# Masked running sums over transposed edges, in place of products with one-hot matrices, in a two-layer graph kernel

## The chip, the core and the metric

The kernel runs on one core of a Trainium2 chip. The core has five engines with queues of their own: PE (TensorE, matrix products), DVE (VectorE), ACT (ScalarE), POOL (GpSimd) and SP (SyncE, which here only issues transfers). Each works through its instructions in the order in which they are written and stops at the first one whose semaphores aren't there yet. The metric is the time of one execution on the device, in microseconds (us), lower is better; 0.2% of it is 2.5 us.

## What is computed

N = 50,000 nodes with D = 128 features, E = 12,500 edges sorted by destination, all float32. Two layers, each with a layer norm and a ReLU ahead:

```python
def _L0_gnn_ref(h, e_ij, src, dst, W1, b1, W2, b2, gamma, beta):
    neigh = jax.ops.segment_sum(h[src], dst, num_segments=N)
    u_edge = jax.ops.segment_sum(e_ij, dst, num_segments=N)
    u = neigh + u_edge
    hid = jax.nn.relu(u @ W1 + b1)
    out = hid @ W2 + b2 + h
    ...
    return normed * gamma + beta
...
def _L1_gnn_ref(nodes, edge_index, edge_features, mw1, mb1, uw1, ub1, uw2, ub2):
    msg_in = jnp.concatenate([nodes[src], edge_features], axis=1)
    messages = jax.nn.silu(msg_in @ mw1 + mb1)
    aggregated = jax.ops.segment_sum(messages, dst, num_segments=nodes.shape[0])
    upd_in = jnp.concatenate([nodes, aggregated], axis=1)
    updated = jax.nn.silu(upd_in @ uw1 + ub1) @ uw2 + ub2
    return nodes + updated
...
h = jnp.maximum(_layernorm(x, axis=-1), 0.0)
x = x + _L0_gnn_ref(h, edge_attr_128, src, dst, ...)
h = jnp.maximum(_layernorm(x, axis=-1), 0.0)
x = x + _L1_gnn_ref(h, edge_index, edge_attr_128, ...)
```

Both `segment_sum` over the destinations are what the change is about.

## The kernel before

Rows go in **groups** of 896 (7 tiles of 128 rows, `G` = 7, `GR` = 896), a partition holding 7 rows. There are 56 groups of nodes (kind DENSE), 14 groups of edges by their source node (SRC) and the same 14 by their destination (DST). `plan` lines up 84 groups: SRC and DENSE in turn (groups 0 to 27), four DENSE, DST and DENSE in turn (32 to 59), then DENSE alone. Every engine runs the same `step` once per **tick** s, and at tick s works on several groups at once, each at another stage of its way: the rows of group s get their first statistics on DVE; group s-2 gets its layer-0 contribution; group s-4 its residual `Z`; group s-5 is transposed on PE; group s-6 goes through the last product; group s-8 is stored. An engine's ticks don't coincide in time with another's: ACT's tick s waits for the chain of small DVE instructions (L1191 to L1204, `minus_mean_rstd`) in DVE's tick s+1. Most ticks lie in hardware loops of four ticks (`Fori`), the others are written out.

A DENSE group q takes this way through the engines, which the prediction follows: ACT writes `h1` (L1007, tick q+4); PE transposes it (L1095, tick q+5); DVE copies that to SBUF as `h1T` (L1290, **at the end** of tick q+6); PE multiplies by `UW` (L1127, tick q+5); ACT applies silu (L990, tick q+5); PE's tick q+6 does a bias (L404), `h` times the identity (L1082), and the product with `silu` (L1086); DVE adds `x` and writes `y` (L1283, tick q+7).

A SRC group q: POOL gathers rows of x (L842); ACT normalizes (L928, tick q); PE transposes the edge features `e_in` (L1104, tick q) and ACT copies them (L965); PE's tick q+1 multiplies them by `MW` (L1137), **behind** L1086 in its order; ACT copies that result (L971) and SP stores it for the messages; DVE's tick q+2 adds `v = h + e` (L1229), which SP stores (`v_scratch`).

A DST group q has the sums. SP loads a window of `v` with one neighbouring row of tiles and the keys in a row; DVE compares them with the keys in columns, 8 comparisons a group (L388, helper `equal_tiles`, tick q-2); PE multiplies 14 times a group, tile by tile, with those one-hot matrices (L395 and L397, helper `neighbour_sums`, tick q-2), which leaves the sums transposed; ACT copies them as `uT` (L948); four products with `W1` (L1044), four ReLUs (L941) and the products with `W2` (L1057) follow, and DVE adds (L1232). POOL adds `x1 + h1` (L851) for the last stage.

Messages (14 steps from tick 64, beside DENSE groups 62 on) gather `h1` of the source, transpose it (L1115), multiply (L1149, L1153), silu (L1018) and store. Updates (14 steps) begin at tick 87 (`UPD0`): the same comparisons and 14 products, a transposition of `h1` (L534) with a copy on DVE (L457), two products (L513, L514), silu (L487), the last product (L505), an addition (L476) and 7 scatters to the output on POOL (L553), which wait once for all stores of `y`.

## Time and profile before

| | us |
|---|---|
| median of 3 runs | 1237.07 (1236.74 to 1237.85) |
| the profiled execution's own time | 1235.22 |
| its span in the trace | 1233.4 |
| DVE busy | 1052.3 (85%) |
| PE busy | 904.6 (73%) |
| ACT busy | 877.6 (71%) |
| POOL busy | 768.3 (62%) |

The span is read from its first instruction to its last; 1.8 us of the execution lie outside it. Busy shares are averages over stages that differ. The stages are told apart by the starts of DVE's `x_beta` addition (L1238), which stands once in every tick: SRC ticks until 341 us, DST ticks from 352 to 718 us, messages from 818 us, the last group's tick at 1014.5 us, then the drain and the updates until the end.

### The profile page before, as it was taken

The numbers are of one execution on the slowest core, as the hardware profiler recorded it, in microseconds if no ns is written. First come the engines' busy times: TensorE is split into PE (matmuls) and PEld (weight loads), VectorE is DVE, ScalarE is ACT, GpSimd is POOL, SyncE is SP. The second block draws the span as 40 slices with busy tenths as digits, with TensorE's granted clock in tenths as the row PEclk, the third lists the DMA queues.
The fourth block names the chain that finished last, engine by engine and source line by source line (L and its number), as shares of the span: only waits on it lengthen the run. The fifth ranks groups of instructions, "written<-read, shape, count | busy, mean of one in ns | idle before, by whom it ended". The sixth has DMA issues, their size and how long they took to land. (4 is left out here: it accounts for less than half of the span.)

```text
span 1233.4 us, 18083 instructions
## 1 busy us (share of the span) xinstructions
PE 904.6 (73%) x4673; PEld 623.6 (51%) x4673; DVE 1052.3 (85%) x2831; ACT 877.6 (71%) x1976; POOL 768.3 (62%) x809
## 2 busy tenths in 40 slices
PE   1315654667658998899888985478988877999990
PEld 1213343344435665666656662236656644677770
DVE  4599899999998889999999999999999999444430
ACT  0468778888878778887888887889999977321210
POOL 5878888888437756888788751187777100047775
PEclk9956677676768999999999996679999989999995
DMA  4465465454443223443334322455666313467730
GB/s 138 65 120 129 110 165 147 134 175 140 124 165 112 86 78 121 145 165 107 111 113 144 133 82 105 142 174 178 202 197 226 129 60 114 162 231 233 244 125 31
DMA packets 72489, 171.52 MB, mean 139 GB/s; under 512 B 19635, under 2 KB 26315, under 8 KB 72418
## 3 DMA queue, kind: packets, MB, share of 16 engines
q1 hardware_dynamic: 53602, 151.21, 38.8%
q0 software_dynamic: 18816, 19.51, 6.4%
q8 instruction: 27, 0.44, 0.1%
q14 instruction: 44, 0.36, 0.1%
HBM read 105.95 MB, written 71.03 MB: 143 GB/s over the span
## 5 line engine op out<-in xcount | busy, mean ns | idle before, releaser
L928 ACT ACTIVATE work<-x_in,minus_mean_rstd,rstd 128x128 f32<-128x128 f32 x588 | 235.1, 481 | 114.7 <-DVE minus_mean_rstd L1204 114.6
L842 POOL DMA_INDIRECT x_in<-in_x,gather_index x196 | 234.4, 1196 | 60.2 <-issue 59.0
L1007 ACT ACTIVATE h<-x,minus_mean_rstd,rstd 128x128 f32<-128x128 f32 x588 | 234.6, 483 | 0.0
L955 ACT ACTIVATE work<-work,minus_mean_rstd,rstd 128x128 f32<-128x128 f32 x588 | 234.3, 481 | 0.0
L1127 PE MATMUL ps<-h1T,UW 128*128 128x512 f32 x224 | 124.8, 690 | 79.9 <-DVE h1T L1290 79.9
L275 DVE BATCH_NORM_STATS2 stats<-x_in 128x6 f32<-128x256 f32 x336 | 141.3, 424 | 22.4 <-DMA x_in<-in_x,gather_index 22.1
L1095 PE MATMUL ps<-ident,h 128*128 128x128 f32 x392 | 64.7, 315 | 109.9 <-ACT h L1007 109.6
L881 POOL DMA_INDIRECT map_value<-slot_of_node_scratch,map_index x98 | 123.7, 1262 | 28.8 <-issue 28.8
L275 DVE BATCH_NORM_STATS2 stats<-work 128x6 f32<-128x256 f32 x336 | 140.5, 419 | 0.0
L865 POOL DMA_INDIRECT slot_of_node_scratch<-map_value,map_index x98 | 122.2, 1247 | 27.8 <-issue 27.3
L1044 PE MATMUL ps<-uT,W 128*128 128x512 f32 x224 | 99.9, 569 | 36.6 <-ACT hidden L941 28.0
L275 DVE BATCH_NORM_STATS2 stats<-x 128x6 f32<-128x256 f32 x336 | 119.4, 418 | 2.9
L1082 PE MATMUL ps<-h,ident 128*128 128x512 f32 x224 | 116.6, 650 | 0.0
L1127 PEld LDWEIGHTS ps<-h1T,UW 128*128 128x128 f32 x224 | 47.4, 229 | 133.0 <-DVE h1T L1290 92.9
L553 POOL DMA_INDIRECT out<-msg_h,gather_index x98 | 96.8, 988 | 28.0 <-issue 26.5
L1086 PEld LDWEIGHTS ps<-UW,silu 128*128 128x128 f32 x784 | 104.5, 205 | 18.6 <-issue 6.7
L1095 PEld LDWEIGHTS ps<-ident,h 128*128 128x128 f32 x392 | 52.6, 163 | 114.0 <-ACT h L1007 91.7
L1086 PE MATMUL ps<-UW,silu 128*128 128x128 f32 x784 | 103.1, 286 | 0.0
L1057 PE MATMUL ps<-W,hidden 128*128 128x128 f32 x784 | 93.5, 277 | 0.0
L1057 PEld LDWEIGHTS ps<-W,hidden 128*128 128x128 f32 x784 | 89.7, 192 | 5.2 <-issue 5.2
L990 ACT ACTIVATE silu<-ps,UB 128x896 f32<-128x896 f32 x56 | 56.2, 1004 | 48.6 <-PE ps L1127 40.2
L1238 DVE TENSOR_TENSOR x_beta<-x_in,beta_row 128x896 f32<-128x896 f32 x84 | 90.8, 1081 | 0.0
...
## 6 DMA issues: line engine op xcount, KB each, us to landing
...
```

What stands on the lines that cost most here:

```text
L275: return dve.bn_stats(st[:, which, 2 * j:2 * j + 2, :].rearrange("p t k -> p (t k)"), paired(rows, j))
L842: pool.indirect_dma_start(out=X[(s + 3) % 4][:, u, :], out_offset=None, in_=x, in_offset=bass.IndirectOffsetOnAxis(ap=IX[n % 2][:, u:u + 1 ...
L865: pool.indirect_dma_start(out=slot_d, out_offset=bass.IndirectOffsetOnAxis(ap=MX[n % 2][:, u:u + 1], axis=0), in_=MV[n % 2][:, u:u + 1], i ...
L881: pool.indirect_dma_start(out=MV[n % 2][:, u:u + 1], out_offset=None, in_=slot_d, in_offset=bass.IndirectOffsetOnAxis(ap=MX[n % 2][:, u:u ...
L928: ins = act.activation(W[s % 4][:, u, :], X[s % 4][:, u, :], ACT.Relu, bias=nb[:, 0, u:u + 1], scale=rs[:, 0, u:u + 1])
L955: ins = act.activation(W[(s - 2) % 4][:, u, :], W[(s - 2) % 4][:, u, :], ACT.Identity, bias=nb[:, 1, u:u + 1], scale=rs[:, 1, u:u + 1])
L1007: ins = act.activation(H1[q % 2][:, u, :], Z[q % 4][:, u, :], ACT.Relu, bias=nb[:, 2, u:u + 1], scale=rs[:, 2, u:u + 1])
L1057: ins = pe.matmul(PS[3][:, u * P:(u + 1) * P], HD[:, c, u * P:(u + 1) * P], W2[:, c, :], start=False, stop=(c == HC - 1), skip_group_check ...
L1082: pe.matmul(PS[2][:, lo:hi], ID[:], flat(H1[(s - 6) % 2])[:, lo:hi], start=False, stop=False, skip_group_check=True)
L1086: ins = pe.matmul(PS[2][:, u * P:(u + 1) * P], S1[n % 2][:, u, :], U2[:], start=False, stop=True, skip_group_check=True)
L1095: ins = pe.transpose(PS[0][:, u * P:(u + 1) * P], H1[(s - 5) % 2][:, u, :], ID[:])
L1127: ins = pe.matmul(PS[0][:, lo:hi], UW[:, 0, :], flat(HT[number(s - 5) % 2])[:, lo:hi], start=True, stop=True)
```

## The change

Both sums over the edges of a destination become **running sums along the free axis**. The summands are held transposed (features on the partitions, edges along the row), a row of masks holds 1 where an edge has the same key as the edge before, and one DVE instruction per group, `tensor_tensor_scan` with multiply and add, computes sum = mask * sum + value over 896 edges; its start is the last column of the group before. The last edge of each key holds the full sum, and the leader of a key, whose row is written out, is now its last edge. Then:

- SRC: `e_in` is transposed as before, and PE's tick q+1 adds the transposed `h` onto it in PSUM, where L1137 stood. ACT copies the pair as `vT`, and DVE's tick q+2 scans it from PSUM where `v` was added. SP stores `eT`, `vT` and the sums and loads the row of masks.
- DST: SP loads the sums straight into `uT`. The key window, the comparisons, the 14 products and ACT's copy of `uT` fall away. `h1` of a DST group is transposed on PE (tick q+5), copied by DVE (tick q+6) and stored, and POOL's addition falls away.
- Messages: both products use `MW` as the stationary side and leave the result transposed, mb1 comes in with ACT's silu, and DVE scans the message five ticks behind its load.
- Updates: the sums and the transposed `h1` are loaded, two products, silu and the last product follow, with no comparison, transposition copy or 14 products. Their first tick is 90 (`UPD0`), and the scatters come three ticks behind a load in place of four.
- No tick lies in a hardware loop any more.

```diff
     loops = []
-    start = 0
-    for part in (first, gap, second, rest):
...
-    upd = len(kinds) + 3
-    lo = upd + 6
-    loops.append((lo, lo + (upd + n_edge_groups - lo) // BODY * BODY))
+    upd = len(kinds) + 6
     return kinds, loops, len(first), len(first + gap + second) + 4, upd
...
+        def segment_sums(dve, n, values):
+
+            first = 0.0 if n == 0 else SUM[(n - 1) % 2][:, GR - 1:GR]
+            return dve.tensor_tensor_scan(SUM[n % 2][:], MASK[n % 2][:], values, first, ALU.mult, ALU.add)
...
-                pe.wait_ge(up_in[n % 2], ring_of(t, 2, 1) * 48)
-                pe.wait_ge(uq_done, i + 1)
-                neighbour_sums(pe, UPS[n % 2][0], VG[n % 2]).then_inc(us_done, 1)
-                pe.wait_ge(uh_in[n % 4], ring_of(t, 4, 1) * 16)
+                pe.wait_ge(ua_in[n % 2], ring_of(t, 2, 1) * 16)
+                pe.wait_ge(uh_in[n % 2], ring_of(t, 2, 1) * 16)
+                for lo, hi in HALVES:
+                    pe.matmul(UPS[n % 2][0][:, lo:hi], UW[:, 0, :], UHT[n % 2][:, lo:hi], start=True, stop=False)
+                    ins = pe.matmul(UPS[n % 2][0][:, lo:hi], UW[:, 1, :], UA[n % 2][:, lo:hi], start=False, stop=True)
+                ins.then_inc(um_done, 1)
+            i, n, there = update(t, 2)
...
+                bias(pe, ps, 1)
                 for u in range(G):
-                    ins = pe.transpose(UPS[n % 2][1][:, u * P:(u + 1) * P], UH[n % 4][:, u, :], ID[:])
-                ins.then_inc(ut2_done, 1)
+                    pe.matmul(ps[:, u * P:(u + 1) * P], UHT[n % 2][:, u * P:(u + 1) * P], ID[:], is_transpose=True,
+                              start=False, stop=False, skip_group_check=True)
...
+                if is_kind(s, SRC):
+                    n = number(s)
+                    if n == 0:
+                        sp.wait_ge(ready, 1)
+                        sp.dma_start(mask_d.rearrange("(t p) -> t p", p=P), MROW[:]).then_inc(mask_stored, 16)
+                        sp.wait_ge(mask_stored, 16)
...
+                    sp.dma_start(MASK[n % 2][:], mask_d[bass.ds(t.at(lambda q: number(q) * GR), GR)].partition_broadcast(P)).then_inc(mask_in[n % 2], 16)
...
-                    row = t.at(lambda q: number(q) * GR, -3)
-                    window(sp, VG[n % 2], v_d, row, window_loaded[n % 2])
-                    sp.dma_start(KR[n % 2][:], keys[bass.ds(row, GR)].partition_broadcast(P)).then_inc(window_loaded[n % 2], 16)
...
+                    sp.dma_start(UT[n % 2][:], sum_d[0, number(s + 3)]).then_inc(ut_in[n % 2], 16)
...
+                if is_kind(s - 1, SRC):
+                    n = number(s - 1)
+                    sp.wait_ge(et_out, t.at(lambda q: number(q) + 1, 1))
+                    sp.dma_start(et_d[n], HD[:, n % 2, :]).then_inc(et_stored[n % 2], 16)
                 if is_kind(s - 2, SRC):
                     n = number(s - 2)
-                    sp.wait_ge(v_done, t.at(lambda q: number(q) + 1, 2))
-                    sp.dma_start(group_rows(v_d, t.at(lambda q: number(q) * GR, 2)), V[n % 2][:]).then_inc(v_stored[n % 2], 16)
...
+                    sp.wait_ge(vt_out, t.at(lambda q: number(q) + 1, 2))
+                    sp.dma_start(vt_d[n], VT[n % 2][:]).then_inc(vt_stored[n % 2], 16)
+                    sp.wait_ge(sum_done, t.at(lambda q: number(q) + 1, 2))
+                    sp.dma_start(sum_d[0, n], SUM[n % 2][:]).then_inc(sum_stored[n % 2], 16)
...
+                if is_kind(s - 5, DST):
+                    n = number(s - 5)
+                    sp.dma_start(group_rows(zd_d, t.at(lambda q: number(q) * GR, 5)), Z[(s - 5) % 4][:]).then_inc(zd_stored[n % 2], 16)
+                if is_kind(s - 7, DST):
+                    n = number(s - 7)
+                    sp.wait_ge(htd_done, t.at(lambda q: number(q) + 1, 7))
+                    sp.dma_start(ht_d[n], HTD[n % 2][:]).then_inc(htd_stored[n % 2], 16)
...
-                if is_kind(s - 5, DST):
-                    n = number(s - 5)
-                    pool.wait_ge(h1_done, t.at(lambda q: q + 1, 5))
-                    if n >= 2:
-                        pool.wait_ge(zh_stored[n % 2], t.at(lambda q: ring(q) - 16, 5))
-                    pool.tensor_tensor(ZH[n % 2][:], Z[(s - 5) % 4][:], H1[(s - 5) % 2][:], ALU.add).then_inc(zh_done, 1)
...
-                    act.copy(UT[:], PS[1][:, 0:GR]).then_inc(ut_done, 1)
...
                 if is_kind(s - 1, SRC):
                     n = number(s - 1)
-                    act.wait_ge(qe_mm, t.at(lambda q: number(q) + 1, 1))
-                    if n >= 2:
-                        act.wait_ge(qe_stored[n % 2], t.at(lambda q: ring(q) - 16, 1))
-                    act.copy(HD[:, 2 + n % 2, :], PS[3][:, 0:GR]).then_inc(qe_done, 1)
+                    act.wait_ge(vt_done, t.at(lambda q: number(q) + 1, 1))
+                    if n >= 2:
+                        act.wait_ge(vt_stored[n % 2], t.at(lambda q: ring(q) - 16, 1))
+                    act.copy(VT[n % 2][:], PS[1][:, 0:GR]).then_inc(vt_out, 1)
...
-                    act.activation(flat(V[n % 2]), PS[3][:, 0:GR], ACT.Silu).then_inc(msg_done, 1)
+                        act.wait_ge(msum_done, i - 1)
+                    act.activation(VT[n % 2][:], PS[3][:, 0:GR], ACT.Silu, bias=MB[:, 0:1], scale=1.0).then_inc(msg_done, 1)
...
-                if is_kind(s + 2, DST):
-                    n = number(s + 2)
-                    pe.wait_ge(window_loaded[n % 2], t.at(lambda q: ring(q, 48), -2))
-                    pe.wait_ge(eq_done, t.at(lambda q: number(q) + 1, -2))
...
+                    if count(s - 5, DST) >= 1:
+                        pe.wait_ge(htd_done, t.at(lambda q: count(q, DST), 5))
                     for u in range(G):
                         ins = pe.transpose(PS[0][:, u * P:(u + 1) * P], H1[(s - 5) % 2][:, u, :], ID[:])
                     ins.then_inc(t_done, 1)
+
+                if is_kind(s - 5, DST):
+                    pe.wait_ge(h1_done, t.at(lambda q: q + 1, 5))
+                    pe.wait_ge(silu_done, t.at(lambda q: count(q, DENSE), 5))
+                    for u in range(G):
+                        ins = pe.transpose(PS[0][:, u * P:(u + 1) * P], H1[(s - 5) % 2][:, u, :], ID[:])
+                    ins.then_inc(htd_t, 1)
...
                 if is_kind(s - 1, SRC):
-                    n = number(s - 1)
-                    if n >= 1:
-                        pe.wait_ge(qe_done, t.at(number, 1))
-                    bias(pe, PS[3], 1)
                     pe.wait_ge(et_out, t.at(lambda q: number(q) + 1, 1))
+                    pe.wait_ge(h_done, t.at(lambda q: q + 1, 1))
                     for u in range(G):
-                        ins = pe.matmul(PS[3][:, u * P:(u + 1) * P], HD[:, n % 2, u * P:(u + 1) * P], MW[:, 1, :],
+                        ins = pe.matmul(PS[1][:, u * P:(u + 1) * P], W[(s - 1) % 4][:, u, :], ID[:], is_transpose=True,
                                         start=False, stop=True, skip_group_check=True)
-                    ins.then_inc(qe_mm, 1)
+                    ins.then_inc(vt_done, 1)
...
+                    pe.wait_ge(mh_done, i + 1)
                     for lo, hi in HALVES:
-                        pe.matmul(PS[3][:, lo:hi], ID[:], flat(MQ[n % 4])[:, lo:hi], start=True, stop=False,
-                                  skip_group_check=True)
-                    pe.wait_ge(mh_done, i + 1)
-                    for u in range(G):
-                        ins = pe.matmul(PS[3][:, u * P:(u + 1) * P], HD[:, n % 2, u * P:(u + 1) * P], MW[:, 0, :],
-                                        start=False, stop=True, skip_group_check=True)
+                        pe.matmul(PS[3][:, lo:hi], MW[:, 1, :], flat(MQ[n % 4])[:, lo:hi], start=True, stop=False)
+                        ins = pe.matmul(PS[3][:, lo:hi], MW[:, 0, :], HD[:, n % 2, lo:hi], start=False, stop=True)
...
                     if is_kind(s - 2, SRC):
                         n = number(s - 2)
-                        dve.wait_ge(e_loaded[n % 2], t.at(ring, 2))
+                        dve.wait_ge(vt_done, t.at(lambda q: number(q) + 1, 2))
+                        dve.wait_ge(mask_in[n % 2], t.at(ring, 2))
+                        if n >= 1:
+                            dve.wait_ge(sum_done, t.at(number, 2))
                         if n >= 2:
-                            dve.wait_ge(v_stored[n % 2], t.at(lambda q: ring(q) - 16, 2))
-                        dve.tensor_tensor(V[n % 2][:], w[:], E[n % 2][:], ALU.add).then_inc(v_done, 1)
+                            dve.wait_ge(sum_stored[n % 2], t.at(lambda q: ring(q) - 16, 2))
+                        segment_sums(dve, n, PS[1][:, 0:GR]).then_inc(sum_done, 1)
...
-                if is_kind(s + 2, DST):
-
-                    n = number(s + 2)
-                    dve.tensor_copy(KC[:], KCF[:, bass.ds(t.at(lambda q: number(q) * G, -2), G + 1)]).then_inc(kc_done, 1)
-                    dve.wait_ge(window_loaded[n % 2], t.at(lambda q: ring(q, 48), -2))
+                i, n, there = message(t, 5)
+                if there:
+                    dve.wait_ge(msg_done, i + 1)
+                    dve.wait_ge(mmask_in[n % 2], t.at(lambda q: 16 * ((q - MSG0) // 2 + 1), 5))
                     if n >= 1:
-                        dve.wait_ge(seg_done, t.at(lambda q: number(q), -2))
-                    dve.wait_ge(kc_done, t.at(lambda q: number(q) + 1, -2))
-                    ins = equal_tiles(dve, KR[n % 2])
-                    ins.then_inc(eq_done, 1)
...
+                    segment_sums(dve, n, VT[n % 2][:]).then_inc(msum_done, 1)
...
+                if is_kind(s - 6, DST):
+                    n = number(s - 6)
+                    dve.wait_ge(htd_t, t.at(lambda q: number(q) + 1, 6))
+                    if n >= 2:
+                        dve.wait_ge(htd_stored[n % 2], t.at(lambda q: ring(q) - 16, 6))
+                    dve.tensor_copy(HTD[n % 2][:], PS[0][:, 0:GR]).then_inc(htd_done, 1)
```

PE's order in the source stage. Before, from the product with `UW` of a DENSE group to the product with `MW` (L1137) of a SRC group, names as in the section on the kernel:

```order
L1127 MATMUL ps<-h1T,UW 128x512 [waits ht_done]
L1127 MATMUL ps<-h1T,UW 128x384
L404 MATMUL ps<-bias_parts,ones 128x512 [waits y_done]
L404 MATMUL ps<-bias_parts,ones 128x384
L1082 MATMUL ps<-h_1,ident 128x512
L1082 MATMUL ps<-h_1,ident 128x384
L1086 MATMUL ps<-UW,silu 128x128 [waits silu_done]
L1086 MATMUL ps<-UW,silu 128x128 x6
L404 MATMUL ps<-bias_parts,ones 128x512 [waits edge_part_done]
L404 MATMUL ps<-bias_parts,ones 128x384
L1137 MATMUL ps<-MW,hidden 128x128 [waits eT_done]
L1137 MATMUL ps<-MW,hidden 128x128 x6
```

Of the changed kernel, the same place (L1080 is the product with `UW`, L1024 and L1028 those with the identity and `silu`, L1087 the transposition of `h`, here `work`):

```order
L1080 MATMUL ps<-h1T,UW 128x512 [waits ht_done]
L1080 MATMUL ps<-h1T,UW 128x384
L381 MATMUL ps<-bias_parts,ones 128x512 [waits y_done]
L381 MATMUL ps<-bias_parts,ones 128x384
L1024 MATMUL ps<-h_1,ident 128x512
L1024 MATMUL ps<-h_1,ident 128x384
L1028 MATMUL ps<-UW,silu 128x128 [waits silu_done]
L1028 MATMUL ps<-UW,silu 128x128 x6
L1087 MATMUL ps<-ident,work 128x128 [waits h_done,eT_done]
L1087 MATMUL ps<-ident,work 128x128 x6
```

The transposition of `work` stands where bias and L1137 stood, behind L1028; what DVE reads at its tick q+2 now comes from there.

DVE's order at the end of a tick in the destination stage. Before:

```order
L275 BN_STATS stats<-x_0 128x6 x3
L1270 COPY key_col_group<-key_col 128x8
L388 TENSOR_SCALAR equal<-key_row,key_col_group 128x128 [waits kc_done,seg_done,window_loaded_1]
L388 TENSOR_SCALAR equal<-key_row,key_col_group 128x256 x6
L388 TENSOR_SCALAR equal<-key_row,key_col_group 128x128
L1283 TENSOR_TENSOR y<-ps,x_1 128x896 [waits y_stored_0,y_mm]
L1191 TENSOR_SCALAR chain<-stats 128x21 [waits h1_done,st_done,chain_done]
```

Of the changed kernel:

```order
L268 BN_STATS stats<-x_0 128x6 x3
L1239 TENSOR_TENSOR y<-ps,x_1 128x896 [waits y_stored_0,y_mm]
L1252 COPY h1T_dst<-ps 128x896 [waits h1T_dst_stored_1,h1_dst_transposed]
L1145 TENSOR_SCALAR chain<-stats 128x21 [waits h1_done,st_done,chain_done]
L1147 TENSOR_SCALAR chain<-chain 128x21 [waits chain_done]
```

The comparisons and their key copy ahead of `y` are gone, and the copy of the transposed `h1` stands behind `y`, waiting for PE.

## Rows read from the trace of the kernel before

**Rows 1.** The page, part 2: granted TensorE clock in 40 slices of 30.8 us.

```profile
PEclk9956677676768999999999996679999989999995
```

**Rows 2.** Windows: length, busy PE, PEld, DVE, ACT, POOL, granted clock, DMA share, GB/s.

```profile
165.50:341.30 175.80, 109.07 (x432) 71.09 (x432) 174.15 (x474) 151.45 (x361) 129.84 (x139) 0.71 0.50 146
487.40:718.60 231.20, 208.33 (x1197) 146.74 (x1197) 228.93 (x605) 194.56 (x433) 182.64 (x175) 1.00 0.38 125
818.40:1014.50 196.10, 165.59 (x873) 113.97 (x872) 192.98 (x508) 176.93 (x400) 111.89 (x111) 0.95 0.51 167
```

**Rows 3.** Timeline, source stage: start us, us, engine, line, operation, tiles, count [idle before].

```profile
260.80 3.35 PE L1127 MATMUL ps<-h1T,UW 128*128 128x512 f32 x4 [2.01 <-DVE h1T L1290]
...
262.86 1.08 DVE L1229 TENSOR_TENSOR v<-work,e_in 128x896 f32<-128x896 f32 x1
...
264.27 1.01 ACT L990 ACTIVATE silu<-ps,UB 128x896 f32<-128x896 f32 x1 [0.90 <-PE ps L1127]
...
264.94 3.35 PE L1082 MATMUL ps<-h,ident 128*128 128x512 f32 x4
...
268.09 1.91 PE L1086 MATMUL ps<-UW,silu 128*128 128x128 f32 x14
...
279.16 1.70 PE L1104 MATMUL ps<-ident,e_in 128*128 128x128 f32 x7
...
281.65 1.08 DVE L1290 COPY h1T<-ps 128x896 f32<-128x896 f32 x1
...
284.84 1.08 DVE L1229 TENSOR_TENSOR v<-work,e_in 128x896 f32<-128x896 f32 x1
```

**Rows 4.** Timeline, DVE: where the sums at ticks 7 and 29 start.

```profile
93.85 1.08 DVE L1238 TENSOR_TENSOR x_beta<-x_in,beta_row 128x896 f32<-128x896 f32 x1
...
341.30 1.08 DVE L1238 TENSOR_TENSOR x_beta<-x_in,beta_row 128x896 f32<-128x896 f32 x1
```

**Rows 5.** Timeline, destination stage, one pair of ticks.

```profile
564.45 1.09 DVE L1238 TENSOR_TENSOR x_beta<-x_in,beta_row 128x896 f32<-128x896 f32 x1
...
570.85 4.61 DVE L388 TENSOR_SCALAR equal<-key_row,key_col_group 128x128 f32<-128x128 int32 x8
...
571.47 2.10 POOL L851 TENSOR_TENSOR x_h<-x,h 128x896 f32<-128x896 f32 x1
571.57 1.72 PE L1086 MATMUL ps<-UW,silu 128*128 128x128 f32 x14
...
575.36 1.07 DVE L1283 TENSOR_TENSOR y<-ps,x 128x896 f32<-128x896 f32 x1
...
581.03 0.39 PE L395 MATMUL ps<-equal,v_window 128*128 128x128 f32 x2
...
584.15 0.93 PE L1095 MATMUL ps<-ident,h 128*128 128x128 f32 x7
...
585.89 0.88 ACT L948 COPY uT<-ps 128x896 f32<-128x896 f32 x1
...
590.14 1.08 DVE L1238 TENSOR_TENSOR x_beta<-x_in,beta_row 128x896 f32<-128x896 f32 x1
```

**Rows 6.** Groups by line: busy us, mean ns of one.

```profile
L1232 DVE TENSOR_TENSOR work<-work,ps 128x896 f32<-128x896 f32 x14 | 15.1, 1079 | 0.0
```

**Rows 7.** Timeline, the drain behind the last group.

```profile
1040.21 1.77 PE L1127 MATMUL ps<-h1T,UW 128*128 128x512 f32 x4 [1.33 <-DVE h1T L1290]
...
1045.77 0.98 PE L1095 MATMUL ps<-ident,h 128*128 128x128 f32 x7
...
1065.23 0.38 PE L395 MATMUL ps<-equal,v_window 128*128 128x128 f32 x2
...
1073.06 1.09 DVE L1283 TENSOR_TENSOR y<-ps,x 128x896 f32<-128x896 f32 x1 [0.38 <-PE ps L1086]
```

**Rows 8.** Chain that ended last: start us, us, what.

```profile
1081.47 9.23 DMA out<-y
...
1091.69 1.03 POOL out L553
```

383 lines of the change are left out of this document (165 added, 218 removed).

## The prediction

> **What bounds the kernel now.** I read the page's busy shares first (DVE 85%, PE 73%), then cut the span into stages by the windows view, and only there asked who waits. In all three windows behind the start-up DVE works nearly without a break: 174.2 of 175.8 us, 228.9 of 231.2, 193.0 of 196.1 [rows 2]. So an edit counts there by what it adds to DVE or takes from it, **and** by any wait that it puts ahead of DVE. PE has time left in the source stage (109 of 176 us) and runs there partly at 1.2 GHz (granted clock 0.71; the tenths in the page's row are 6 and 7), while in the destination stage it is at 2.4 GHz (1.00) and nearly full, 208 of 231 us [rows 1, 2]. At the end the chain of waits is the store of the last `y` (9.2 us) and then the scatters on POOL, one behind the other [rows 8].
>
> **Source stage: a new wait.** The first question is when DVE gets what it scans. Before, `v = h + e` (L1229) needs only ACT's `h` and runs at 262.86 and 284.84, 21.98 us apart for a SRC and a DENSE tick [rows 3]. Now the scan needs the transposed `h`, which stands in PE's order where L1137 stood, behind L1086. And L1086 is the end of a chain that begins with DVE: `h1T` copied (281.65 + 1.08), then PE's L1127 starts at once; in the pair before, L1127 starts at 260.80 (3.35 us), silu on ACT at 264.27, bias, identity product at 264.94 (3.35 us), L1086 at 268.09 for 1.91 us, end 270.00 [rows 3]. From L1127's start to L1086's end that is 9.2 us. Seven transpositions follow, 1.70 us as L1104 shows [rows 3], and 0.1 us until DVE starts: 11.0 us. On DVE, between the copy of `h1T` (end 282.73) and L1229 (284.84) lie only 2.1 us [rows 3]. **DVE so waits about 9 us in each SRC tick**, and everything queued behind the scan on DVE waits with it: the addition of the constant row, both statistics, the chain that releases ACT's next tick. The next `h1T` copy is behind that too, so the wait doesn't shrink from pair to pair; it closes a loop. Nothing later can catch up, since DVE was already the bound.
>
> Length of a new pair: L1229's start to the next L1127's start was 282.8 - 262.9 = 19.9 us; less L1229 itself (1.0 from start to start), plus the scan S, plus 11.0: 29.9 + S.
>
> **The scan S.** The trace has none. From below: an addition with a PSUM operand over the same 896 columns is 1.08 us (L1232) [rows 6], about 1.0 from start to start. From above: a scan multiplies and then adds onto its own last result, two dependent steps an element where the addition has one, so twice that row, 2.1 us. I take 2.0, near the upper end, because each element must wait for the one before; the row of the 128x896 addition on POOL, 2.10 us [rows 5], is the same size. Both ends stay for the range: 28 scans, so the lower end is worth 28 us less.
>
> The Trainium skill ("DVE: opcode table, instruction layouts, handler registers and perf-mode slots", section 6, Datapath and trigger behaviour) states that the built-in `tensor_tensor_scan` program routes its result back to an earlier stage and runs at half throughput. By that page the scan would be an estimated 2 us and the upper end holds; by a rate of one element per cycle the total below would fall by 28 us. No row here shows which.
>
> A new pair is then 31.9 us. Eleven pairs have it, from DVE's tick 7 to its tick 29: the source groups before the fourth find no L1086 ahead of them. That stretch took 341.3 - 93.9 = 247.4 us [rows 4]; 11 x 31.9 = 351. That is **+103.5 us** (waits for gathered rows in it, some 5 us, disappear under the longer pairs and are counted so). The first three source groups: three scans for three additions (3.0) and, for the third, the wait for ACT's copy and the transposition, about 2: **+5**. What goes at no price here: L1137 and its bias on PE; ACT's copy of `vT` stands for that of the edge part; SP's three additional transfers a group go beside an idle half of the DMA engines (share 0.50) [rows 2]; POOL's gathers get more time.
>
> **Destination stage.** DVE loses the comparisons and their key copy: `y` begins at 575.36, the comparisons took 4.61 from 570.85, of which a part is standing behind POOL's addition at 571.47 (2.10 us), which goes as well [rows 5]. It gains a copy like `h1T`'s, 1.0. By DVE alone a pair of 25.7 us (564.45 to 590.14) falls by 3.7. But `y` needs L1086, which ends at 571.57 + 1.72 = 573.29; without ACT's `uT` copy (585.89, 0.88 us, 0.8 from start to start) ahead of it in ACT's tick it ends at 572.5 [rows 5]. So **the comparisons partly hid a wait for PE**: `y` starts at 572.5, the new copy is over at 574.5, where `y` before was over at 576.4. I count 1.8 us a pair. PE itself loses 3.1 us (581.03 to 584.15) and gains 0.9 for one more transposition [rows 5], 21 of 23.9 us. Nine pairs: -16. Ticks 30 to 39: the comparisons of tick 30 (-2.2), the 3.1 us on PE in ticks 35 and 37, where PE is the bound as its window is full, and little in the others: -10. Four more copies at ticks 58 to 64, +4. Sum **-22**.
>
> **Messages.** Fourteen DENSE ticks take one scan more each, on a DVE that has no gap (193 of 196 us) [rows 2]: 14 x 2.0 = **+28**. It stands late in its tick, behind ACT's silu, and the row of masks is loaded a tick earlier, so I count no wait. The two products cost PE what the identity and the seven products did.
>
> **Drain and updates.** Before, the first update's products and transposition (from 1065.23, 4 us) stand ahead of the last L1086, whose `y` comes at 1073.06 [rows 7]. In the new order update work begins two PE ticks later, so `y` is some 4 us earlier, and its store isn't queued behind three groups of update loads on SP: it was issued only at 1081.47, and lands 9.2 us later [rows 8]. New: `y` at 1069.3, landed at about 1076. The scatters need more than that: loads of the second update (about 1077, since they stand behind that store), its four products at PE (3), then bias, transposition, last product (3.2) and DVE's addition (1.1): 1085 in place of 1091.69 [rows 8]. The 98 scatters behind it are the same and follow each other without a gap: **-7**. SP's own new wait (the masks written at tick 0) and the few set-up instructions lie under the first gathers: 0, at most 3. Writing out the loops: 0; ticks that were already written out are as long as looped ones.
>
> **Sum.** 103.5 + 5 - 22 + 28 - 7 = +107, onto the profiled execution's own 1235.2: 1342. The median of the runs is 1.9 us above that execution, so **1344 us**.
>
> **Rivals.**
> A, PE at 2.4 GHz in the source stage: in the drain, L1127 starts at 1040.21 and L1086 is over when L1095 starts at 1045.77, 5.6 us; with a transposition of 0.98 [rows 7] 6.6 in place of 11.0. Pair 27.5, total 1344 - 48 = 1296. For it: the work comes in one run. Against: the granted clock is 0.71 there now, and PE has more idle time between its runs in a longer pair. If instead all stands at 1.2 GHz, about 1.3 more a pair, 1358.
> B, PE's clock falls in the message ticks too: they grow from 11.5 us (17 ticks in 196.1 us) [rows 2] to 13.5 with PE's work as it is, about 10 us; with L1127, the two message products, bias, identity and L1086 at half speed (each twice as long) `y` comes late. 2 us a tick on top: 1372.
> C, no wait for PE (the transposition done in time): then DVE's sum alone decides, +14 (SRC scans), -22, +28, -7: 1250.
> D, the other side of zero: as C, and the scan as cheap as an addition (0, -22, +14, -7), and in the destination stage PE keeps up, -17 more: 1205. One mechanism: DVE's own sum of work is all that counts, and it falls by 3.7 us a pair where only 1 us a scan is added in the messages. It decides from the point at which the transposed `h` is there within the 2.1 us that DVE leaves.
>
> **How the numbers follow.** Forecast with its own uncertainties (clock mix, S between, 10 us in the destination stage): 0.70. A 0.10, B 0.08, C 0.05, D 0.05, others 0.02. The range reaches from A's far side, with S somewhat cheaper, to B: 1282 to 1378. A measurement can tell about 0.2% from no change. Slower: all but D and a bit of C, 0.93; same 0.01; faster 0.06.
>
> **What would show it.** In the profile after: waits of DVE's scan on PE's transposition, of about 9 us, eleven of them, and x_beta additions 32 us apart in two ticks; scans of 2.0 us; pairs of 24 us in the destination stage with DVE's `y` waiting 1 to 2 us for L1086; message ticks of 13.5 us; the first scatter about 1092 + 107 = 1199 us into the span. The forecast is wrong if the transposition doesn't stand behind L1086 in fact, if silu or L1086 ends much sooner at a higher clock, or if the message ticks start to wait for PE.

## The result and the profile after

The changed kernel takes **1402.8 us** (median of 4 runs, 1392.0 to 1409.9) beside 1237.5 for the kernel before in the same session: a ratio of **1.133**, 95% interval 1.128 to 1.138. The forecast was 1344 with a range of 1282 to 1378. The direction was right, the size wasn't: 165 us slower and not 107. The profiled execution of the changed kernel has a span of 1408.1 us, some 7 us above the median's.

The windows view, cut at the same points of the program (the starts of DVE's `x_beta` additions of ticks 7, 29, 65 and 84), first of the kernel before, then of the changed one. Columns: stretch, length, busy PE, PEld, DVE, ACT, POOL, granted TensorE clock, DMA share, GB/s.

```profile
0.00:93.90 93.90, 20.06 (x80) 16.05 (x80) 61.61 (x191) 36.20 (x85) 67.50 (x82) 0.84 0.54 107
93.90:341.30 247.40, 150.55 (x594) 97.74 (x594) 239.93 (x651) 210.31 (x499) 187.34 (x197) 0.71 0.51 143
341.30:796.40 455.10, 379.46 (x2048) 261.76 (x2048) 434.67 (x1176) 375.93 (x849) 285.77 (x280) 0.93 0.36 119
796.40:1014.50 218.10, 180.49 (x918) 121.88 (x919) 214.77 (x567) 194.41 (x442) 125.19 (x125) 0.92 0.51 169
1014.50:1233.40 218.90, 174.06 (x1034) 126.21 (x1032) 101.35 (x254) 60.72 (x105) 102.47 (x126) 0.92 0.49 161
```

```profile
0.00:96.90 96.90, 14.38 (x58) 11.46 (x58) 63.40 (x194) 36.16 (x84) 69.29 (x87) 1.00 0.50 142
96.90:411.20 314.30, 119.05 (x495) 81.05 (x495) 252.10 (x650) 209.82 (x499) 176.34 (x192) 0.68 0.45 140
411.20:837.80 426.60, 343.72 (x1754) 223.98 (x1754) 395.70 (x1063) 364.64 (x837) 264.17 (x266) 0.93 0.37 125
837.80:1166.50 328.70, 211.19 (x782) 122.05 (x783) 242.86 (x581) 194.50 (x441) 122.47 (x125) 0.77 0.44 152
1166.50:1408.10 241.60, 157.58 (x638) 91.14 (x638) 55.32 (x115) 47.66 (x91) 101.99 (x126) 0.81 0.33 115
```

Read the lengths first, then DVE's busy time beside them. What came of each stage, and what had been forecast:

| stage | before | after | difference | forecast |
|---|---|---|---|---|
| up to tick 7 | 93.9 | 96.9 | +3.0 | +5 |
| source groups, ticks 7 to 29 | 247.4 | 314.3 | +66.9 | +103.5 |
| destination groups, to 65 | 455.1 | 426.6 | -28.5 | -22 |
| messages, to 84 | 218.1 | 328.7 | **+110.6** | +28 |
| last groups and updates | 218.9 | 241.6 | **+22.7** | -7 |

PE, DVE and ACT all do less than before in sum (PE 846 us beside 905, DVE 1009 beside 1052). What grew is idle time: in the source stage 62 of 314 us of DVE, in the messages 86 of 329. Not every step of these lengths belongs to the change: in the traces of those kernels below that leave a stage as it is, the source stage took 307.6 to 320.0 us, the destination stage 426.5 to 427.2, the messages 324.9 to 328.7 and the end 238.5 to 249.8. The granted clock in the messages fell as well, from 0.92 to 0.77; whether as a cause or in the wake of the idle time, the experiments tell.

**Source stage.** The timeline of one pair of the changed kernel, and the same PE and DVE lines of a later pair. L1080 is the product with `UW`, L1028 the one with silu, L1087 the transposition, L280 the scan; in brackets the idle time ahead. These rows answer to [rows 3].

```profile
247.97 1.77 PE L1080 MATMUL ps<-h1T,UW 128*128 128x512 f32 x4 [1.96 <-DVE h1T L1246]
...
250.15 1.77 PE L1024 MATMUL ps<-h,ident 128*128 128x512 f32 x4
...
251.76 1.72 PE L1028 MATMUL ps<-UW,silu 128*128 128x128 f32 x14
...
253.32 0.93 PE L1087 MATMUL ps<-ident,work 128*128 128x128 f32 x7
254.34 2.08 DVE L280 TENSOR_TENSOR_SCAN sumT<-same_key_row,sumT,ps 128x896 f32<-128x896 f32 x1 [3.99 <-issue]
...
329.41 3.36 PE L1080 MATMUL ps<-h1T,UW 128*128 128x512 f32 x4 [1.94 <-DVE h1T L1246]
...
339.12 0.93 PE L1087 MATMUL ps<-ident,work 128*128 128x128 f32 x7
340.14 2.08 DVE L280 TENSOR_TENSOR_SCAN sumT<-same_key_row,sumT,ps 128x896 f32<-128x896 f32 x1 [8.36 <-issue]
```

The chain stands as forecast: transposition behind L1028, scan 0.1 us behind the transposition. But it is 6.3 us long from L1080's start to L1087's end where PE is at 2.4 GHz, and 9.5 to 10.6 us where most of it runs at 1.2; the seven transpositions at its end take 0.93 us, as at 2.4 GHz, in all eleven pairs. Six of the eleven are of the short kind (27.2 us, scan waiting 4.0), the first took 28.5 (a chain of 7.5) and the other four 30.4 to 31.5. The eleven waits of the scan are 59.9 us together. The scan itself takes 2.08 us.

**Messages.** The waits view between 837.8 and 1166.5 us (engine, what waits, for what: us in total, times, longest), and the timeline of one tick. L961 is the silu that makes the messages, L743 the load of the mask row, L747 the store of the messages, L751 the store of the sums of two groups before.

```profile
DVE sumT L280 <- DMA sumT_scratch<-sumT: 74.5, 12, 8.1
```

```profile
986.43 0.33 SPq L737 DMA_DIRECT2D msg_h<-h_src_scratch  x1
986.68 0.99 ACT L961 ACTIVATE vT<-ps,MB 128x896 f32<-128x896 f32 x1
986.80 0.43 SPq L738 DMA_DIRECT2D e_in<-eT_scratch  x1
987.28 0.43 SPq L743 DMA_DIRECT2D same_key_row<-same_key_scratch  x1
987.75 0.43 SPq L747 DMA_DIRECT2D msgT_scratch<-vT  x1
988.23 0.44 SPq L751 DMA_DIRECT2D sumT_scratch<-sumT  x1
...
997.21 2.08 DVE L280 TENSOR_TENSOR_SCAN sumT<-same_key_row,sumT,vT 128x896 f32<-128x896 f32 x1 [8.14 <-DMA sumT_scratch<-sumT]
```

The sums being stored at 988.23 belong to the group two before the one whose silu is at 986.68. They had been scanned from 954.56 us on, two scans before the one at 997.21 and 34 us before their store was issued. SP hadn't come to their store, since it stood for the loads of hidden rows (which wait for a product of the messages) and for the silu. The scan of the present group needs the same silu, and then the store's landing as well, some 8 to 9 us later.

**Updates.** The timeline of two groups. L417 loads `h1T_dst`, L457 is the first product, L473 the last, L432 the addition.

```profile
1281.60 0.32 SPq L417 DMA_DIRECT2D h1T_dst<-h1T_dst_scratch  x1
...
1284.94 2.05 PE L457 MATMUL ps<-h1T_dst,UW 128*128 128x512 f32 x2 [3.37 <-DMA h1T_dst<-h1T_dst_scratch]
...
1292.33 1.73 PE L473 MATMUL ps<-UW,h1T 128*128 128x128 f32 x14
...
1294.09 0.32 SPq L417 DMA_DIRECT2D h1T_dst<-h1T_dst_scratch  x1
1294.09 1.09 DVE L432 TENSOR_TENSOR y<-ps,x_in 128x896 f32<-128x896 f32 x1 [11.40 <-PE ps L473]
```

A loop of 12.5 us here (11.5 in the next turn): the load waits for the last product of the group that used its buffer, PE's next product waits 3.4 us for the load. POOL has seven scatters for each group, and now stands idle between one group's and the next's. The first scatter is at 1236.1, 69.6 us behind tick 84 (77.2 before): that is the 7 us of the forecast, though not a fixed gain, as kernels with the same drain have 69.5 to 76.9 us there. From the first scatter to the end it is 172.0 us where it was 141.7.

### The profile page after: what moved, and what is told of

Its sections match the earlier page's. It is cut to its first block and busy times, and to the rows that moved or that the text cites. A ratio compares the mean times of both kernels' runs of the same rounds, so it can differ in the third digit from the quotient of the medians.

```text
span 1408.1 us, 14305 instructions
## 1 busy us (share of the span) xinstructions
PE 845.9 (60%) x3726; PEld 529.7 (38%) x3726; DVE 1009.4 (72%) x2596; ACT 852.8 (61%) x1948; POOL 734.3 (52%) x794
## 5 line engine op out<-in xcount | busy, mean ns | idle before, releaser
L796 POOL DMA_INDIRECT x_in<-in_x,gather_index x196 | 231.5, 1181 | 58.6 <-issue 58.6
L1080 PE MATMUL ps<-h1T,UW 128*128 128x512 f32 x224 | 133.5, 732 | 178.3 <-DVE h1T L1246 178.3
L386 POOL TENSOR_TENSOR sink<-ones 1x1 f32<-1x1 f32 x84 | 22.6, 269 | 266.1 <-ACT work L876 125.0
L1080 PEld LDWEIGHTS ps<-h1T,UW 128*128 128x128 f32 x224 | 48.8, 240 | 237.1 <-DVE h1T L1246 198.1
L829 POOL DMA_INDIRECT map_value<-slot_of_node_scratch,map_index x98 | 120.5, 1230 | 32.6 <-issue 32.6
L848 POOL DMA_INDIRECT msg_h<-h_dst_scratch,gather_index x98 | 115.3, 1177 | 31.0 <-issue 31.0
L813 POOL DMA_INDIRECT slot_of_node_scratch<-map_value,map_index x98 | 108.4, 1106 | 27.8 <-issue 27.8
L432 DVE TENSOR_TENSOR y<-ps,x_in 128x896 f32<-128x896 f32 x14 | 15.3, 1091 | 143.7 <-PE ps L473 143.7
L493 POOL DMA_INDIRECT out<-y,gather_index x98 | 96.6, 986 | 33.2 <-issue 33.2
L1024 PE MATMUL ps<-h,ident 128*128 128x512 f32 x224 | 113.4, 634 | 0.0
L1028 PEld LDWEIGHTS ps<-UW,silu 128*128 128x128 f32 x784 | 104.9, 206 | 19.2 <-issue 5.5
L1028 PE MATMUL ps<-UW,silu 128*128 128x128 f32 x784 | 104.0, 288 | 0.9 <-ACT silu L932 0.9
```

The source lines that it names most:

```text
L493: pool.indirect_dma_start(out=out, out_offset=bass.IndirectOffsetOnAxis(ap=IX[n % 2][:, u:u + 1], axis=0), in_=UY[n % 2][:, u, :], in_offs ...
L796: pool.indirect_dma_start(out=X[(s + 3) % 4][:, u, :], out_offset=None, in_=x, in_offset=bass.IndirectOffsetOnAxis(ap=IX[n % 2][:, u:u + 1 ...
L829: pool.indirect_dma_start(out=MV[n % 2][:, u:u + 1], out_offset=None, in_=slot_d, in_offset=bass.IndirectOffsetOnAxis(ap=MX[n % 2][:, u:u ...
L848: pool.indirect_dma_start(out=MH[n % 4][:, u, :], out_offset=None, in_=hd_d, in_offset=bass.IndirectOffsetOnAxis(ap=IX[n % 2][:, u:u + 1], ...
L1024: pe.matmul(PS[2][:, lo:hi], ID[:], flat(H1[(s - 6) % 2])[:, lo:hi], start=False, stop=False, skip_group_check=True)
L1028: ins = pe.matmul(PS[2][:, u * P:(u + 1) * P], S1[n % 2][:, u, :], U2[:], start=False, stop=True, skip_group_check=True)
```

## The experiments

The theory behind the first runs: nothing in the new instructions is dear, but in three places a transfer or a transposition stands in a queue behind something that it doesn't need, or waits for one of two buffers.

**Sums' store first.** In SP's tick the store goes ahead of the loads of hidden rows.

```diff
+                i, n, there = message(t, 6)
+                if there:
+                    sp.wait_ge(msum_done, i + 1)
+                    sp.dma_start(sum_d[1, i], SUM[n % 2][:]).then_inc(msum_stored[n % 2], 16)
                 i, n, there = message(t)
                 if there:
...
-                i, n, there = message(t, 6)
...
```

> One edit to the changed kernel: SyncE issues the store of message group i-2's running sums ahead of the two blocks that wait in the same tick, so it no longer stands behind the store of the messages, which waits for the silu of group i. Theory Q (the scan of group i waits for a store that is queued behind the same silu that the scan itself waits for, and that takes some 9 us to land): the waits of VectorE for the sums' store, 74.5 us in 12, fall under 10 us; message ticks go from about 21 to 14 to 15 us, and the whole goes from 1403 to about 1325 us (1310 to 1340). Rival T (the transfers of the message stage are too slow as such, wherever they are queued): the wait stays above 4 us a tick and the gain is under 35 us. Rival C (TensorE's clock of 0.74 in this stage paces the ticks): the wait of VectorE moves to the silu of the messages, and the gain is under 25 us.

Measured: 1374.7 us (ratio to the kernel before 1.105, 1.097 to 1.112), message stage 289.2. A gain of 28 us and not of 80: the theory as put was too simple. No wait for the store is left, but 40.7 us of wait in 9 remain at the scan. The timeline shows what came next:

```profile
976.23 0.43 SPq L747 DMA_DIRECT2D same_key_row<-same_key_scratch  x1
...
982.01 2.08 DVE L280 TENSOR_TENSOR_SCAN sumT<-same_key_row,sumT,vT 128x896 f32<-128x896 f32 x1 [3.56 <-issue]
```

and the one-line view of that load says when it lands:

```profile
DMA to landing us min/median/max: 5.5/5.6/5.7
```

976.23 and 5.6 are 981.8: the scan now waits for its mask row, which stands behind the same loads of hidden rows.

**Message store cut short.** The store of `msgT`, which is only read where the destinations are out of order, writes 64 bytes.

```diff
-                    sp.dma_start(mt_d[i], VT[n % 2][:]).then_inc(msg_stored[n % 2], 16)
+                    sp.dma_start(mt_d[i, 0:1, 0:16], VT[n % 2][0:1, 0:16]).then_inc(msg_stored[n % 2], 16)
```

> One edit to the changed kernel: the store of the messages (read only when the destinations are out of order, which they are not here) writes 64 bytes in place of 459 KB; its wait for the silu and its place in SyncE's order stay. The sums' store behind it then moves alone. Theory Q with shared bandwidth (of the 9 us from issue to landing about 4 are the message store ahead of it): the scan's wait falls from about 7.5 to about 4 us a tick, the whole by about 45 us, to 1355 to 1365 us. If the 9 us are the sums' store's own, nothing changes (1395 to 1410). If instead the traffic of the whole stage is what paces it, the gain is more than from the re-ordered kernel run beside it.

Measured: 1394.7 us (1.123, 1.117 to 1.128), message stage 306.7 beside 328.7. The 8 us of the medians are at the edge of what the intervals part; the 22 us of the stage are clear. The sums' store lands in 6.3 us in place of 8.1 (medians of five). So sharing with the message store is 1.8 us of its landing, not the 4 that I had expected; most is its own, and its place in the queue matters more.

**Both first.** Sums' store and mask load go ahead of the loads of hidden rows.

```diff
...
+                i, n, there = message(t, 4)
+                if there:
+                    if n >= 2:
+                        sp.wait_ge(msum_done, i - 1)
+                    sp.dma_start(MASK[n % 2][:], mask_d[bass.ds(i * GR, GR)].partition_broadcast(P)).then_inc(mmask_in[n % 2], 16)
                 i, n, there = message(t)
...
```

> Of the changed kernel, SyncE issues both the store of the running sums of group i-2 and the load of the mask row of group i ahead of the loads of hidden rows, which wait for a product of the messages; the kernel with the sums' store alone moved still showed a scan that began at 982.01 us, 0.2 us after the landing (5.6 us) of a mask load issued at 976.23. Theory Q2 (two transfers that the scan needs stand behind waits for the same group's product and silu, and mending one uncovers the other): the scan's waits go under 5 us in all, message ticks to 13.4 to 14 us as in the four ticks without gathers there, the stage from 21 to 14 us a tick, the whole from 1403 to 1305 to 1320 us. Rival M (the mask row, 448 KB read once for each of 128 partitions, is a slow transfer): still 2 us or more of wait a tick, 1340 to 1360. Rival G (the replacement of rows by GpSimd's gathers sets the tick, some 17 us): 1360 to 1375, and VectorE waits for the silu.

Measured: 1330.7 us (1.079, 1.074 to 1.085), message stage **245.5**, ticks of 13.4 to 13.7 us, and no wait of the scan at all:

```profile
946.83 0.99 ACT L961 ACTIVATE vT<-ps,MB 128x896 f32<-128x896 f32 x1
...
950.79 2.08 DVE L280 TENSOR_TENSOR_SCAN sumT<-same_key_row,sumT,vT 128x896 f32<-128x896 f32 x1
...
951.81 0.43 SPq L728 DMA_DIRECT2D sumT_scratch<-sumT  x1
```

The stage is 27.4 us longer than before: 14 scans of 2.0, which is what the prediction had summed. With nothing but SP's order changed the granted clock of the stage went from 0.77 to 0.88, with the same products: its fall was in the wake of the waits and not their cause. Nor does it set the length here: at 979.5 us a stretch of 13.5 us has a clock of 0.75 and the next one 1.00, and both hold one tick of 13.5 us. The total came out 10 us above the expectation, 8 of them since the part behind tick 84, which this edit leaves alone, took 249.8 us there and not 241.6.

**Four update buffers.** The sums also go to `vT`'s two buffers, `h1T_dst` to two of the messages' buffers.

```diff
...
-            if n >= 2:
-                sp.wait_ge(uy_mm, i - 1)
-            sp.dma_start(UHT[n % 2][:], ht_d[i]).then_inc(uh_in[n % 2], 16)
+            if n >= 4:
+                sp.wait_ge(uy_mm, i - 3)
+            sp.dma_start(UHT[n % 4], ht_d[i]).then_inc(uh_in[n % 4], 16)
...
```

> One edit to the changed kernel: the updates' two loaded operands (sums and h1T_dst) have four buffers each instead of two, so that the load of group n waits for the product of group n-4. Theory L (the loop of the updates is load of h1T_dst, product, silu, y, and back to the load through its buffer): TensorE's waits for that load, 45 us in 13, fall under 12, the groups come every 9 to 10 us in place of 11.2 to 12.5, the whole falls by about 30 us, to 1368 to 1380. Rival G (the products at a granted clock of half pace it): under 8 us. Rival D (the loads themselves, three of 459 KB a group and one scatter, are slow): the wait stays, under 8 us.

Measured: 1373.8 us (1.108, 1.102 to 1.115), as expected. The end behind tick 84 is 213.4 us in place of 241.6. Two additions in a row:

```profile
1290.59 1.09 DVE L435 TENSOR_TENSOR y<-ps,x_in 128x896 f32<-128x896 f32 x1 [8.27 <-DMA out<-y,gather_index]
...
1299.96 1.09 DVE L435 TENSOR_TENSOR y<-ps,x_in 128x896 f32<-128x896 f32 x1 [8.27 <-DMA out<-y,gather_index]
```

9.37 us apart, and what they wait for is the scatter: POOL is the bound of the updates again. The rival of a slow clock isn't out with that: the products of 512 columns are shorter here too, 0.69 us in the mean beside 1.07 (second number behind the bar; first this kernel, then the changed one).

```profile
L460 PE MATMUL ps<-h1T_dst,UW 128*128 128x512 f32 x16 | 9.7, 693 | 3.7 <-DMA h1T_dst<-h1T_dst_scratch 3.7
```

```profile
L457 PE MATMUL ps<-h1T_dst,UW 128*128 128x512 f32 x26 | 25.2, 1071 | 45.2 <-DMA h1T_dst<-h1T_dst_scratch 45.2
```

**Filler products.** To tell the loop from the clock, with two buffers as in the changed kernel, PE does five products that nobody reads while it would stand idle for the load:

```diff
+                if n >= 2:
+                    for k in range(5):
+                        pe.matmul(UPS[n % 2][0][:, 0:512], ID[:], W1[:, 0:512], start=True, stop=True)
                 pe.wait_ge(ua_in[n % 2], ring_of(t, 2, 1) * 16)
```

> One edit to the changed kernel, nothing of its result: in each update group from the third, TensorE does five products of 128x512 that nobody reads, ahead of its wait for the loaded operands, in place of standing idle for 3.2 to 3.75 us (5 x 0.5 us at 2.4 GHz, 5 x 1.0 at 1.2). With four buffers the turns went to 9.37 us, but the real products were also shorter there (mean 0.69 us in place of 1.07 of those of 512 columns). Theory L+C (the turn of 11.2 to 12.5 us is the closed loop over the load, and 3 us of it are products at half clock, which fall back since TensorE stands idle in each turn): the products go to 0.5 us each, the granted clock from 0.75 to over 0.9, turns to 9.5 to 10.5, the whole from 1403 to 1375 to 1388. Theory L alone (the clock isn't set by these pauses): it stays at 0.75, and the fillers at half clock come 1.5 us late in each turn: 1405 to 1430.

Measured: 1383.9 us (1.115, 1.111 to 1.120), 19 less by **more** work. The same group, and the window from 1218 us on:

```profile
L460 PE MATMUL ps<-h1T_dst,UW 128*128 128x512 f32 x26 | 13.3, 595 | 3.7 <-DMA h1T_dst<-h1T_dst_scratch 3.7
```

```profile
1218.00:1390.00 172.00, 140.69 (x578) 79.53 (x578) 16.38 (x15) 15.12 (x15) 102.07 (x126) 0.93 0.43 147
```

The same stretch of the changed kernel, from its first scatter to its end:

```profile
1236.10:1408.10 172.00, 104.57 (x395) 59.50 (x395) 14.19 (x13) 12.09 (x12) 101.62 (x124) 0.75 0.36 123
```

The clock is 0.93 in place of 0.75 and the products take 0.60 us; a turn is 10.26 us (the additions start at 1246.58, 1256.84, 1267.10 and so on). The changed kernel has 11.92 in the mean (1234.19 to 1377.26 in 12 turns), the one with four buffers 9.37. Of the 2.55 us between, **1.7 went with the clock** in the closed loop and 0.9 are left with the loop itself: theory L+C. From the first scatter to the end it is 152.1 us, beside 172.0 with two buffers and 141.3 with four. The pause opened by the load cost more through the clock than by itself.

**Transposition first.** In the dense tick behind a source group PE transposes ahead of `y` (L1028).

```diff
+                if is_kind(s - 1, SRC):
+                    pe.wait_ge(et_out, t.at(lambda q: number(q) + 1, 1))
...
                 if is_kind(s - 6, DENSE):
```

> One edit to the changed kernel: in a source pair's dense tick TensorE transposes the source group's hidden rows first, ahead of the y products, in place of behind y, the transposes of h1 and U. Theory P (the scan waits for the place of that transposition in TensorE's order): the scan's waits of 4.0 us (and 7 to 8 in the slow pairs) fall to about 2.3 us, pairs go from 27.2 and 30.4 to 31.5 us to about 25.3, and the whole falls by 25 to 40 us, to 1363 to 1378. Rival H (y, which now comes later by seven transposes, holds VectorE's y and so gives the time back): under 10 us. Rival S (the scan's own 2.08 us and its neighbours on VectorE set the pair): no change.

Measured: 1376.5 us (1.110, 1.106 to 1.114); source stage 281.2 in place of 314.3, pairs of 25.4, the scan waiting 2.1 to 2.8.

**Edge copy ahead of the normalization as well**, on ACT.

> Beside the transposition put first on TensorE, ScalarE copies the transposed edge rows ahead of its normalization in the source tick, in place of behind it. The kernel with TensorE's part alone left 2.1 to 2.8 us of wait at each scan and pairs of 25.3 us. Theory P (what is left is the way from that copy over seven transpositions to the scan): the waits go under 0.7 us, pairs to 23 us, another 22 to 28 us off: 1348 to 1356. Rival R (the transposition also needs the hidden rows of ScalarE, done no earlier): no change beside the kernel with TensorE's part, 1372 to 1380. Rival N (the normalization behind the copy comes late for VectorE's multiplication): the wait moves there, 1365 to 1380.

Measured: 1375.7 us, source stage 282.0: nothing on top. The total is the one that rival R gave, but not for its reason. The timeline of this kernel (L899 the edge copy, L1088 the product with `UW`, L1022 the transposition):

```profile
228.82 0.88 ACT L899 COPY hidden<-ps 128x896 f32<-128x896 f32 x1
...
229.90 3.35 PE L1088 MATMUL ps<-h1T,UW 128*128 128x512 f32 x4 [1.94 <-DVE h1T L1246]
233.04 1.70 PE L1022 MATMUL ps<-ident,work 128*128 128x128 f32 x7
...
234.84 2.08 DVE L280 TENSOR_TENSOR_SCAN sumT<-same_key_row,sumT,ps 128x896 f32<-128x896 f32 x1 [2.56 <-issue]
```

The transposition could start at 229.70, and begins when L1088, the last product of PE's tick before, is over. First in its tick is still behind something; the kernel with the transposition ahead of that product, below, tests this reading.

**Hidden chunk behind y**, for the 1.4 to 1.7 us that DVE waits for `y` in the destination stage: PE's products for the third part of the hidden layer go behind those that `y` needs.

> One edit to the changed kernel: in the ticks ahead of a destination group TensorE's product of the third hidden chunk stands behind the y products in place of ahead of them. In the changed kernel VectorE waits 1.4 to 1.7 us for y in each of 14 such ticks (one of 3.8), some 24 us. Theory Y (y is late by its place in TensorE's order): pairs go from 23.85 to about 22.3 us, the whole by 15 to 24 us, to 1380 to 1388. Rival E (TensorE and ScalarE, busy 12.2 and 12.4 us of a tick of 13.3, are full there): the wait moves to the aggregate or stays, under 5 us.

Measured: 1394.5 us (1.127, 1.124 to 1.130), destination stage 413.3 beside 426.6. The 8 us of the medians aren't clear of noise, as this interval overlaps that of the changed kernel (1.128 to 1.138). The 13 us of the stage are, and they are less than the 15 to 24 expected: steady pairs fall from 23.85 to 22.1, but in ticks 35 and 37 PE is busy for all of 14.7 us and DVE waits 3.2. There the rival's full engine is the bound.

**All of these together.**

> All the re-orderings together on the changed kernel: sums' store and mask load first in the messages, four update buffers, transposition and edge copy first in the source stage, hidden chunk behind y in the destination stage. If each gives in the sum what it gives alone (some 92, 29, 50 and 18 us as measured or expected), it runs at 1403 - 189 = about 1214 us, 2% faster than the kernel before (1237). If a common limit stands behind them (a clock that falls as VectorE waits less, or transfers that collide), it stays above 1240. If it is between 1210 and 1240, the masked sums are worth having once the queues and places around them are made for them.

Measured: 1250.5 us (1.012, 1.008 to 1.015). The alone-gains of 72, 29, 27 and 8 us sum to 136, and together they are worth 152. The medians hide that the gains add up: by the stages of the traces those that each edit gives where it acts (messages 83.2, behind tick 84 28.2, source stage and what lies ahead of it 35.1, destination stage 13.3) sum to 160, and the combined trace is 161 shorter. No common limit stands behind them. It stays above the estimate of 1214 since that had put 92, 50 and 18 us for messages, source and destination stage.

**Transposition ahead of `UW`'s product**, one tick of PE earlier, on top of all of these.

```diff
+                if is_kind(s, SRC):
+                    pe.wait_ge(et_out, t.at(lambda q: number(q) + 1))
+                    pe.wait_ge(h_done, t.at(lambda q: q + 1))
...
                 if is_kind(s - 5, DENSE):
                     pe.wait_ge(ht_done, t.at(lambda q: number(q) + 1, 5))
```

> On top of the four re-orderings together (1250.5 us), the source group's transposition goes one tick earlier on TensorE, ahead of the product with UW of that tick. Where it stood first in the dense tick, the trace showed it (233.04 us) right behind that product (229.90 to 233.25, which itself had waited for VectorE's h1T), while its own inputs were ready at 229.70; the scan then began at 234.84 after 2.56 us of wait. Theory P2 (the scan waits only for the transposition's place in TensorE's order, twice over): the scan's waits of 2.1 to 2.8 us in 10 pairs go under 0.5, source pairs from 25.4 to 22.9 to 23.2 us, the whole from 1250 to 1222 to 1230 us, about 1% faster than the kernel before. Rival U (the product that now comes 1.6 us later makes silu and VectorE's y late): the wait moves to y, 1240 to 1252. Rival H (hidden rows of ScalarE are the limit): no change.

Measured: **1227.7 us (median of 6 runs), ratio 0.993, 0.991 to 0.995**: 0.7% less than the kernel before, a small gain, but the interval leaves 1 out. DVE's waits in the source stage are 4.2 us, all for gathered rows, and the scan follows without one. Its timeline and its windows of the three middle stages:

```profile
193.34 0.88 ACT L902 COPY hidden<-ps 128x896 f32<-128x896 f32 x1
194.27 1.76 PE L1084 MATMUL ps<-ident,work 128*128 128x128 f32 x7 [1.79 <-ACT hidden L902]
197.09 2.08 DVE L280 TENSOR_TENSOR_SCAN sumT<-same_key_row,sumT,ps 128x896 f32<-128x896 f32 x1
...
220.59 2.07 DVE L280 TENSOR_TENSOR_SCAN sumT<-same_key_row,sumT,ps 128x896 f32<-128x896 f32 x1
```

```profile
93.70:350.80 257.10, 125.74 (x495) 85.48 (x495) 250.67 (x652) 210.30 (x498) 194.19 (x194) 0.68 0.51 172
350.80:770.30 419.50, 344.13 (x1755) 228.99 (x1756) 394.23 (x1064) 365.66 (x838) 256.96 (x266) 0.90 0.37 128
770.30:1016.10 245.80, 195.16 (x782) 115.02 (x782) 242.58 (x580) 194.21 (x439) 137.60 (x125) 0.87 0.60 202
```

Pairs are 23.5 us apart (197.09 to 220.59). The source stage is 9.7 us longer than before (11 scans for 11 additions), the destination stage 35.6 shorter, the messages 27.7 longer. Beside the kernel without this last step the destination stage is 7.5 us longer in the trace (412.0 there): DVE's waits for `h1T`, for `y` and for gathered rows are 2.8, 2.3 and 2.2 us longer there.

**That placing alone**, on the changed kernel. Two things move here, PE's transposition and ACT's edge copy ahead of its normalization.

> The same placing (transposition ahead of the product with UW in the source tick, edge copy ahead of the normalization) on the changed kernel alone, without the other re-orderings. Theory P2: the source stage, 314 us in the changed kernel and 281 with the transposition first in the dense tick, falls to about 254; the whole from 1403 to 1343 to 1350 us. Rival U or H: it stays at 280 us and 1370 to 1378.

Measured: 1346.4 us (1.090, 1.087 to 1.093). The windows line of the source stage:

```profile
94.10:352.90 258.80, 129.20 (x495) 86.61 (x495) 250.76 (x651) 210.76 (x499) 195.27 (x196) 0.68 0.51 174
```

That gives back 55 us of the 67 that the stage had lost, and no wait of the scan is left; the other 11 are the scans. It is the price of the transposition's place, with the copy that it waits for. How much would have come without moving the copy no run shows: above, PE's transposition starts 0.05 us behind the end of that copy.

**An addition for each scan**, in the kernel with everything. What comes out are no sums any more: mask and value are added, and the running sum is left out.

```diff
-            return dve.tensor_tensor_scan(SUM[n % 2][:], MASK[n % 2][:], values, first, ALU.mult, ALU.add)
+            return dve.tensor_tensor(SUM[n % 2][:], MASK[n % 2][:], values, ALU.add)
```

> The kernel with all re-orderings, with each of the 28 scans replaced by one addition of the same two operands in the same place (the running sums are left out of what is computed; all waits, stores and loads stay): the price of the scan where nothing else is late. A scan takes 2.08 us, an addition of this size 1.07: if the scans lie on the path in all places (VectorE paces source and message ticks), 28 times 1.0 us less than the kernel with the scans, about 1197 beside 1225. If something else paces these ticks, under 10 us less.

Measured: 1203.7 us, 24.0 less, or 0.86 us for each of 28 scans. The scans lie on the path nearly everywhere, and are dearer than an addition by what the rows say (2.08 and 1.08). The source stage is 247.9 us there, as in the kernel before (247.4).

## Why the prediction was right and wrong, by its own steps

- **Source stage: a new wait. The place was right, the size of one term wrong.** DVE waits for the transposition behind L1028 in each source tick, as forecast, and the edit that takes it away gives 55 us back. The term that was mis-sized is the chain: 11.0 us were taken from a pair of the kernel before in which PE ran at 1.2 GHz (L1127 3.35, L1082 3.35) [rows 3]. In the changed kernel six of eleven pairs had 6.3 us, at 2.4 GHz, and even the slow ones had 9.5 to 10.6. The scans' waits came to 59.9 us and not 11 times 9, and the stage to +66.9 in place of +103.5. Rival A had the price of a pair right for those six (27.5, measured 27.2), and its chance was put at 0.10.
- **The scan S, 2.0: right.** 2.08 from PSUM and 2.09 from SBUF. What the Trainium skill states ("DVE: opcode table, instruction layouts, handler registers and perf-mode slots", section 6, Datapath and trigger behaviour), a scan at half throughput, agrees with the trace: 2.08 beside 1.08 us for an addition of the same size. 28 scans for an estimated 28 us, and 24 measured.
- **Destination stage -22: right within its bounds**, -28.5. `y` waits 1.4 to 1.7 us for L1028 there, which the prediction had as what takes the comparisons' place, and with that wait gone the stage falls by another 13.
- **Messages, +28, "I count no wait": this step failed, and it is the largest miss, 83 us.** It looked at what the scan costs on DVE and at whose silu it follows. It didn't ask what the scan's output buffer waits for. With two buffers for the sums the scan of group i needs the store of group i-2, and the prediction never followed that store to its place on SP, behind waits for the very same group i. It also took the mask row to be loaded a tick earlier; it was issued at 987.28, in the same burst as the rest, since an instruction's place in the code is when the engine may come to it and not when it comes. With both put right the stage is +27.4.
- **Drain and updates, -7: the first half right, the second failed.** The first scatter comes 7.6 us earlier (in other kernels with the same drain 0.3 to 7.7). But that the 98 scatters "follow each other without a gap" was carried over from the kernel before. Here a closed loop over a load with two buffers takes 11.9 us a group, more than the 9.4 of the scatters: 30 us, of which the fillers give 20 back through the clock alone. The prediction counted the second update's load once, on the way to the first scatter, and not as a part of each turn.
- **Rival B**, a lower clock in the message ticks, was seen (0.77) but isn't what made them long: with the queues in order the stage has 0.88 with the same products, and ticks at 0.75 are as long as ticks at 1.00.
- **Rivals C and D**, DVE's own sum is all that counts, were given 0.05 each for the change as it was made. They describe the kernel that the change can become. C's 1250, with -35.6 measured in the destination stage for its -22, would be about 1236 (an estimate), and 1227.7 was measured. D's 1205 needs besides a scan as cheap as an addition: it is no cheaper than 2.08, and with additions in the scans' places 1203.7 was measured.

The sum: the misses are -37 (source), -7 (destination), -2 (start), +83 (messages) and +30 (updates), together +67, which is the difference between the 175 us of the two spans and 107. By the medians of the runs the miss is 59. One overestimate hid a part of two omissions: that the total came as near as it did is luck.
